# A scan that multiplies a third of its inputs anew: W_x of 22 of 64 steps from x' and row factors, the first two norms' powers apart in the first eight tiles, 11 warm-up rounds for 12

## The edit

W_x of a tile is wf_T times x', each column scaled by its token's factor of the last norm. The change names a list REDO of steps: of steps 19 to 51 those with (s - 18) not divisible by three, 22 in all. Their W_x is not loaded in the scan. In its place their factors, read back from `rs_rows` and split in two f32r parts, are spread over all partitions by two matmuls with a picking column; VectorE multiplies x' with them into the slot of W_x; TensorE adds wfs_T (wf_T with the batch norm's scale in it) times that and V times the state in one bank, and ScalarE reads that bank itself, with no VectorE step between. wfs_T is made in steps 2 to 8. The warm-up goes over 11 rounds for 12, while the last twelve steps of W_x are loaded early as before. In the first eight tiles of phase 1 the power of norm "0" is computed ahead of that of norm "1", in two instructions of four elements with waits of their own. The wait for the prepared key weights on TensorE moves from the start of phase 1 to its first use, and so does the preparation of the first norm's rows.

```diff
--- before.py
+++ after.py
@@ -21,13 +21,15 @@
     HB = key_d.shape[1] // C
     BLK = N // C
     SQ = 32
-    WARM = 12
+    WARM, TAIL = 11, 12
     TOL = 2.0 ** -21
     G = B
     PAIR_A, PAIR_B = 1, 4
     AHEAD = 10
     SLOTS = 18
+    REDO = [s for s in range(SLOTS + 1, L - TAIL) if (s - SLOTS) % 3]
     LN_EPS = 1e-5
+    FILL = 8
     LATE = 2
     BN_EARLY = 122
 
@@ -52,6 +54,7 @@
 
         ident = sb("ident", C)
         ones = sb("ones", C)
+        row_pick = sb("row_pick", len(REDO), f32r, rows=SQ + len(REDO))
         center = sb("center", C)
         neg_half = sb("neg_half", 2 * BLK)
         eps_a, eps_b = sb("eps_a", 2 * BLK), sb("eps_b", 2 * BLK)
@@ -71,7 +74,7 @@
         y2_hi, y2_lo = sb("y2_hi", N, f32r), sb("y2_lo", N, f32r)
 
 
-        tail = sb("tail", WARM * NC)
+        tail = sb("tail", TAIL * NC)
         ahead = sb("ahead", AHEAD * 2 * NC)
         arena = sb("arena", (SLOTS - AHEAD) * 2 * NC)
         arena_at = [0]
...
...
@@ -188,6 +193,10 @@
 
             return isinstance(base, int) and base + n == k
 
+        def filling(base, n):
+
+            return isinstance(base, int) and 0 <= base + n < FILL
+
         def later(base, n):
 
             return not isinstance(base, int) or base + n > 0
@@ -234,10 +243,28 @@
             return ahead[:, k * 2 * NC:(k + 1) * 2 * NC] if k < AHEAD else arena[:, (k - AHEAD) * 2 * NC:(k - AHEAD + 1) * 2 * NC]
 
         def wx_step(s):
-            return tail[:, (s - L + WARM) * NC:(s - L + WARM + 1) * NC] if s >= L - WARM else slot(s)[:, 0:NC]
+            return tail[:, (s - L + TAIL) * NC:(s - L + TAIL + 1) * NC] if s >= L - TAIL else slot(s)[:, 0:NC]
 
         def xp_step(s):
             return slot(s)[:, NC:2 * NC]
+
+
+        RP = SQ + len(REDO)
+        wf, diag, wfs_T = (value_T[:, k * C:(k + 1) * C] for k in range(3))
+        rse_rows = [ln0_rows[0:RP, t * N:(t + 1) * N] for t in range(TPS)]
+        rse_parts = [y2_hi[0:RP, :], y2_lo[0:RP, :]]
+
+        def rse_place(i):
+
+            return len(REDO) // 2 * (i % 2) + i // 2
+
+        def rse_spread(i, g):
+            bank = banks[4 + 2 * (i % 2) + g * CH // N]
+            return bank[:, g * CH % N:g * CH % N + CH]
+
+        def tail_due(s):
+
+            return 32 if s % SLOTS < AHEAD else 16
 
         def group(ap, g):
             return ap[:, g * CH:(g + 1) * CH]
@@ -297,11 +324,23 @@
             def load_xp(s):
                 sp.dma_start(xp_step(s), columns(xp_d, s)).then_inc(xp_in[s % SLOTS], 16)
 
+            def load_rows():
+
+                sp.wait_ge(rse_split, 1)
+                raw = rs_rows.rearrange("(n k c) -> n k c", k=2, c=N)
+                half = len(REDO) // 2
+                for r in range(2):
+                    for t in range(TPS):
+                        first = TPS * REDO[r] + t + PAIR_B
+                        rows = raw[first:first + 3 * TPS * (half - 1) + 1:3 * TPS, 1, :]
+                        for at in (0, SQ):
+                            sp.dma_start(rse_rows[t][at + r * half:at + (r + 1) * half, :], rows).then_inc(rse_raw, 16)
+
             def load_tail(s):
 
                 for k in range(TPS):
                     sp.wait_ge(wx_stored[k], 16 * (s + 1))
-                sp.dma_start(wx_step(s), columns(wx_d, s)).then_inc(tail_in[s - L + WARM], 16)
+                sp.dma_start(wx_step(s), columns(wx_d, s)).then_inc(wx_in[s % SLOTS], 16)
 
             load_and_store(0, 0)
             sp.dma_start(ln0_rows[:, :], ln0_rows_d).then_inc(rows_ready, 16)
@@ -319,8 +358,10 @@
                 if m < NT - 32 + 2 * AHEAD:
                     s = (m - NT + 32) // 2
                     load_xp(s) if m % 2 else load_wx(s)
+                if m == NT + 4:
+                    load_rows()
                 n = m - 10 - 3
-                if n % TPS == TPS - 1 and L - WARM <= n // TPS < L:
+                if n % TPS == TPS - 1 and L - TAIL <= n // TPS < L:
                     load_tail(n // TPS)
             for s in range((NT + 11 - 1 - 10 - 3 + 1) // TPS, L):
                 load_tail(s)
@@ -334,7 +375,7 @@
             for s in range(L):
                 sp.wait_ge(added, TPS * (s + 1))
                 sp.dma_start(columns(out, s), xp_step(s)).then_inc(out_done[s % 4], 16)
-                if s + SLOTS < L - WARM:
+                if s + SLOTS < L - TAIL and s + SLOTS not in REDO:
                     for g in range(G):
                         sp.wait_ge(z_mm[g], WARM + s + 1)
                     load_wx(s + SLOTS)
@@ -405,6 +446,8 @@
                     value(0)
                     wait(pe, hid_ok[1], base + n4 + 1)
                     value(1).then_inc(kva_mm, 1)
+                if is_tile(base, n3, 0):
+                    pe.wait_ge(dve_prep, 13)
                 if live(base, n3):
                     wait(pe, y2_hi_ok, base + n3 + 1)
                     wait(pe, y2_lo_ok, base + n3 + 1)
@@ -458,7 +501,6 @@
             pe.matmul(p_kv[:, HB:HB + 1], rec_wT, b2, start=True, stop=True)
             pe.matmul(p_hc[:, :], center[:, :], key_g, start=True, stop=True)
             pe.matmul(p_wx[:, 0:C], center[:, :], rec_g, start=True, stop=True).then_inc(pe_prep, 1)
-            pe.wait_ge(dve_prep, 13)
             phase1(pe, step)
 
             pe.wait_ge(t1_ok, NT)
@@ -477,10 +519,37 @@
                 for g in range(G):
                     pe.wait_ge(y_ok[g], w)
                     v_y(g, warm_y[g])
+            def spread(i):
+
+                if i > 1:
+                    pe.wait_ge(redo_ok, G * (i - 1))
+                for t in range(TPS):
+                    mm = pe.matmul(banks[4 + 2 * (i % 2) + t][:, :], row_pick[:, rse_place(i):rse_place(i) + 1].to_broadcast([RP, C]),
+                                   rse_parts[t], start=True, stop=True)
+                mm.then_inc(redo_mm, 1)
+
             for s in range(L):
+                if s == 2:
+                    pe.transpose(banks[6][:, 0:C], wf_T[:, :], ident[:, :]).then_inc(wf_turned, 1)
+                if s == 6:
+                    pe.wait_ge(diag_ok, 2)
+                    pe.matmul(banks[7][:, 0:C], wf[:, :], diag[:, :], start=True, stop=True).then_inc(wfs_mm, 1)
+                if s == REDO[0]:
+                    pe.wait_ge(wfs_ok, 1)
                 for g in range(G):
                     pe.wait_ge(y_ok[g], WARM + s)
-                    v_y(g, group(wx_step(s - 1), g) if s else first_y[g])
+                    y = group(wx_step(s - 1), g) if s else first_y[g]
+                    if s in REDO:
+                        pe.wait_ge(redo_ok, G * REDO.index(s) + g + 1)
+                        pe.matmul(banks[g][:, 0:CH], wfs_T[:, :], group(wx_step(s), g), start=True, stop=False)
+                        pe.matmul(banks[g][:, 0:CH], V_T, y, start=False, stop=True).then_inc(z_mm[g], 1)
+                    else:
+                        v_y(g, y)
+                if s + 4 in REDO:
+                    if s + 4 == REDO[0]:
+                        pe.wait_ge(rse_split, 2)
+                        pe.wait_ge(rse_cut, 2 * TPS)
+                    spread(REDO.index(s + 4))
 
             pe.wait_ge(agreed, 1)
             pe.transpose(banks[4][0:1, 0:C], agree_all[:, :], ident[:, :]).then_inc(flag_mm, 1)
@@ -520,6 +589,10 @@
                 dve.memset(triple[:, 0:1], float(BN_EARLY * N)).then_inc(bn_dve, 1)
                 dve.tensor_copy(triple[:, 1:2], bn_mv[:, 0:1]).then_inc(bn_dve, 1)
                 dve.tensor_scalar(triple[:, 2:3], bn_mv[:, 1:2], float(BN_EARLY * N), None, ALU.mult).then_inc(bn_dve, 1)
+
+            def prepare_rows():
+                dve.wait_ge(rows_ready, 16)
+                dve.tensor_scalar(g0_row, g0_row, KAPPA, None, ALU.mult).then_inc(dve_prep, 1)
 
             def prepare_products():
                 dve.wait_ge(weights_in, 16 * 5)
@@ -562,7 +635,10 @@
                     wait(dve, wx_ok, base + n10 + 1)
                     dve.bn_stats(bn_parts[:, bass.ds((base + n10) * 6, 6)], wx[n10 % 2]).then_inc(bn_ok, 1)
                 if live(base, n1):
-                    wait(dve, rs_a_ok, base + n1 + 1)
+                    if filling(base, n1):
+                        wait(dve, rs_0_ok, base + n1 + 1)
+                    else:
+                        wait(dve, rs_a_ok, base + n1 + 1)
                     wait(dve, xn_ok, base + n1)
                     dve.scalar_tensor_tensor(out=shift0[:, :], in0=means("0"), scalar=-1.0, in1=rs_a[n1 % 2][:, 0:BLK],
                                              op0=ALU.mult, op1=ALU.mult).then_inc(shift0_ok, 1)
@@ -612,6 +688,8 @@
                         wait(dve, var_a, base + n0)
                     wait(dve, shift0_ok, base + n0)
                     mean_var("0")
+                if is_tile(base, n0, 0):
+                    prepare_rows()
                 if first(base, n1):
                     prepare_products()
                 if live(base, n1):
@@ -638,8 +716,6 @@
 
             dve.wait_ge(pool_prep, 14)
```

(83 more changed lines are left out.)

## The program it belongs to

```python
x = x + conv_ref(_ln_c(x), ...)          # ln0, ln1, silu(y1) @ W_out, ln2, gated FFN with W_key, W_recep, W_value; twice, and out1 + out2
t = _to_tokens(x)                        # b, 16384 tokens, c
# _L0_ffn_ref(_ln_t(t), W, V, gamma, beta):
Wx = einsum('bti,hi->bth', x, W)
Wx = (flat - mean) * rsqrt(var + BN_EPS) * gamma + beta     # over all tokens
def step(yt, wx_t):
    yt = sigmoid(wx_t + yt @ V.T)
    return (yt, yt)
_, ys = lax.scan(step, y0, swapaxes(Wx, 0, 1))              # 16384 steps in a row
t = t + ys
```

## Where the time went without the edit

| | us |
|---|---|
| three executions, median (range) | 1552.2 (1551.92 to 1553.7) |
| the profiled execution: its time, its span | 1550.98, 1549.2 |
| first and last scan matmul with a state in `ahead` / `tail` (L473): step 1, step 63 | 1357.2, 1513.0 |
| PE busy, share of the span | 1439.3, 93% |
| DVE busy | 1354.0, 87% |
| ACT busy | 1334.8, 86% |
| POOL busy | 1131.6, 73% |
| mean granted clock of TensorE, in full speed | 0.988 |

### Its profile

How to read it: one execution, slowest core, us unless ns; L and a number is a source line. 1 busy time by engine, 2 the same in 40 slices (tenths; PEclk the granted TensorE clock), 3 DMA queues, 4 the chain that set the end, 5 groups by cost and what they waited for, 6 DMA issues and landing times.

```text
span 1549.2 us, 32885 instructions
## 1 busy us (share of the span) xinstructions
PE 1439.3 (93%) x6385; PEld 985.4 (64%) x6385; DVE 1354.0 (87%) x5717; ACT 1334.8 (86%) x2742; POOL 1131.6 (73%) x1053
## 2 busy tenths in 40 slices
PE   3999999999999999999999999999999999897570
PEld 2666666666666666666666666666666666575350
DVE  4899999999999999999999999999999987796473
ACT  3899999999999999999999999999999987596471
POOL 5777777777777777777777777777777773199875
PEclk9999999999999999999999999999999999999996
DMA  2354545555554455555545455666655544899999
GB/s 93 128 155 156 157 155 157 160 163 163 162 151 158 157 155 156 161 163 163 162 156 152 158 156 187 210 217 217 212 195 177 186 154 151 303 360 417 418 413 375
DMA packets 129324, 305.48 MB, mean 197 GB/s; under 512 B 21888, under 2 KB 22016, under 8 KB 129280
## 3 DMA queue, kind: packets, MB, share of 16 engines
q1 hardware_dynamic: 128560, 304.17, 59.2%
q10 hardware_dynamic: 720, 0.86, 0.2%
HBM read 203.75 MB, written 101.20 MB: 197 GB/s over the span
## 4 chain that ended last, share of the span: by engine, by line
PE 86%; DMA 5%; POOL 2%; issue 2%; ACT 1%; DVE 1%; SPq 0%; POOLq 0%; DVEq 0%; ACTq 0%
PE bank L392 28%; PE bank L371 11%; PE bank L376 10%; PE bank L378 10%; PE bank L377 9%; PE bank L383 7%; PE bank L442 7%; PE bank L473 4%; DMA out<-ahead 2%; DMA arena<-w_x 2%; DMA out<-arena 1%; POOL ahead L891 1%; ACT tail L802 1%; POOL rs_a L849 0%; DMA arena<-rs_rows 0%
## 5 line engine op out<-in xcount | busy, mean ns | idle before, releaser
L392 PE MATMUL bank<-arena,value_T 128*128 128x512 f32 x1024 | 481.4, 592 | 0.4 <-DVE arena L636 0.4
L860 POOL TENSOR_TENSOR arena<-arena,ln_rows 128x512 f32<-128x512 f32 x128 | 164.7, 1287 | 240.2 <-ACT arena L755 240.2
L505 DVE BATCH_NORM_STATS2 st<-arena 128x6 f32<-128x128 f32 x1536 | 317.2, 273 | 8.3 <-POOL arena L863 8.3
L376 PE MATMUL bank<-y_hi,key_lo 128*128 128x512 f32 x512 | 323.5, 632 | 0.0
L392 PEld LDWEIGHTS bank<-arena,value_T 128*128 128x128 f32 x1024 | 183.9, 190 | 134.2 <-issue 122.6
L371 PE MATMUL bank<-ident,arena 128*128 128x128 f32 x1536 | 232.8, 274 | 13.6 <-ACT arena L762 12.0
L755 ACT ACTIVATE arena<-arena,shift,rs_a 128x128 f32<-128x128 f32 x512 | 209.8, 482 | 21.2 <-DVE shift L567 19.1
L849 POOL TENSOR_TENSOR rs_a<-veps_a,neg_half 128x8 f32<-128x8 f32 x129 | 211.4, 1639 | 14.5 <-POOL veps_a L845 6.6
L876 POOL TENSOR_TENSOR rs_b<-veps_b,neg_half 128x8 f32<-128x8 f32 x130 | 214.2, 1648 | 10.3 <-POOL veps_b L868 0.2
L371 PEld LDWEIGHTS bank<-ident,arena 128*128 128x128 f32 x1536 | 187.8, 142 | 51.4 <-ACT arena L762 15.5
L762 ACT ACTIVATE arena<-arena,shift,rs_a 128x128 f32<-128x128 f32 x512 | 210.1, 483 | 4.4 <-DVE shift L581 4.4
(11 more groups left out here) (126 smaller groups left out, 2940.6 us busy)
## 6 DMA issues: line engine op xcount, KB each, us to landing
arena<-rs_rows SPq DMA_DIRECT2D x130, 512.0 KB, 4.9
arena<-in_x_t SPq DMA_DIRECT2D x128, 256.0 KB, 4.8
arena<-in_x_c SPq DMA_DIRECT2D x128, 256.0 KB, 5.2
x_prime<-arena SPq DMA_DIRECT2D x128, 256.0 KB, 2.1
w_x<-arena SPq DMA_DIRECT2D x128, 256.0 KB, 5.0
ahead<-x_prime SPq DMA_DIRECT2D x40, 512.0 KB, 7.0
out<-ahead SPq DMA_DIRECT2D x40, 512.0 KB, 7.3
ahead<-w_x SPq DMA_DIRECT2D x30, 512.0 KB, 10.0
```

The source lines that it names most:

```text
L376: pe.matmul(bank, lo, m_hi, start=True, stop=False)
L392: return pe.matmul(p_kv[:, :], value_T[:, j * C:(j + 1) * C], hid[j], start=(j == 0), stop=(j == HB - 1))
L505: s_ = dve.bn_stats(st[k][:, 6 * j:6 * j + 6], tile[:, j * C:(j + 1) * C])
```

## Forecast, written ahead of the run

It took TensorE to bound the scan and GpSimd's adds the end: about 5 us from the scan (1544.5 against 1549.2) and 4 from the fill, together 9 to 10. Expected 1542 us, 1533 to 1550, 0.84 for faster.

## On the chip

Change in run time: -0.23%.

The changed kernel takes 1548.0 us (median of 12 runs, 1545.0 to 1550.6) against 1551.5 us of the kernel before beside it (12 runs): ratio 0.9977, 95% interval 0.9968 to 0.9986. So it is faster by 0.23%, 3.5 us, where 9 to 10 us were forecast. The profiled execution took 1546.8 us, its span is 1545.0 us against 1549.2.

What follows compares the result with a forecast made beforehand.

Steps and rivals of the forecast that it cites:

- the fill: First tiles of phase 1: half-width power, started without waiting for the second norm, saves 4 us; first full tiles' matmuls start earlier.
- The change of bound: Scan: three steps, two redone, cost TensorE 10.0 us and the queues 8.8, so TensorE becomes the bound.
- the two matmuls that spread a step's factors: Each redone scan step: two added TensorE matmuls, put at 0.46 us.
- The other matmuls of a redone step: Scan on TensorE: the usual 1.82 us plus four more f32 matmuls, another 1.82 us.
- A plain step: Scan on TensorE: 8 matmul rows a step, 1.82 us.
- The term for VectorE's early work: Early scan steps: VectorE, nearly full, gets the row splits and first two scalings; 6 us of delay added.
- The end: After GpSimd's adds end at 1539.5, store and exit bring 1544.5 us against 1549.2.
- The adds: From step 52 GpSimd's adds set the end: 2 x 1.37 us a step, 32.5 us for twelve, to 1539.5.
- The first rounds of the chain of a tile: Fill: half-width power saves 1.9 us in each of two rounds and 0.6 in the next ones.
- Step 52: Scan: starts near 1504 us, after 166.6 us of steps and 6 us of VectorE delay.
- the start of step 0: Scan: one warm-up round less lets step 0 start near 1353.4 us.

## Looking back

### Why the forecast of 9 to 10 us came out as 3.5 us

**The main cause: the new scan asks more of TensorE than it takes off the queues.** It gained nothing, and all of the gain is the fill's. With the fill's part of the change alone the kernel took 1548.2 us (ratio 0.9968, interval 0.9954 to 0.9981), with all of it 1548.0 us (ratio 0.9977, 0.9968 to 0.9986). The new scan takes 22 loads of 512 KB off the queues, 27.7 us of their time, and puts 54.6 us of matmuls on TensorE: 22 times 1.82 us for the extra four pairs and 0.66 us for the spread. TensorE had some 43 us idle there (179.9 us from its first to the end of its last scan matmul, less 75 rounds and steps of 1.82). So the bound passed from the queues to TensorE and went past the balance: with half of the redone steps (11 of 22) the kernel took 1534.1 us, ratio 0.9873. Had the queues still been the limit, 11 more loads would have made it slower by 14 us.

**The change of bound was forecast rightly, its size was not: this is the step that failed.** The forecast put three steps at 10.0 us of TensorE against 8.8 us of the queues, and gave the scan a gain of 5 us. Three steps took 10.34 us. The largest failed term is the two matmuls that spread a step's factors, put at 0.46 us. 0.23 us each is the pace of f32r matmuls of 512 columns in phase 1, as the chain of waits of the changed kernel has it there:

```profile
600.52 0.23 PE bank L417
600.75 0.23 PE bank L418
```

The spread took 0.66 us on that chain, 0.20 more in each of 22 steps, 4.4 us in all. The weights of these matmuls are one column broadcast to 128, and the trace does not say which part of the 0.66 us is due to that. Two smaller misses cancelled by luck. The other matmuls of a redone step were put at twice 1.82 us, 3.64, and took 3.65: seven pairs ran faster than put, at 0.43 us each, and the first pair behind the spread took 0.63 us. A plain step between redone ones takes TensorE 1.73 us, not 1.82, which is the pace of the early steps, in which TensorE also waits some 0.26 us a step for ScalarE; so three steps were off by 0.3 us and not by 0.4.

**The term for VectorE's early work was nearly right in size, wrong in make-up.** 6 us were put for the splits of the row factors in two parts and the first scalings of x' by them. From step 1 to step 6 the scan took 15.6 us for the 9.1 us of five plain steps, 6.5 us more; steps 6 to 15 ran at 1.84 us each, and the scalings, which read one operand from PSUM and take 0.42 us each beside GpSimd's adds, cost nothing that the chain shows. The stall is two casts and two subtractions, 5.8 us of VectorE, that take 2.2 us when GpSimd is idle. Moved into VectorE's wait ahead of the warm-up, they cost nothing: 1541.5 us, ratio 0.9927, and 5.8 us less from step 1 to the end. So this stall reaches the end in full. That it would have vanished under the queues in the scan before is argued and was not run. The stall has a second price that the profile of the changed kernel happens not to show. In the three other profiled kernels that kept it, TensorE's granted clock, at full speed in step 1, fell to 0.50, the lower of its two levels (1.2 GHz), after TensorE had stood idle for 3.1 us ahead of step 4, and from step 1 to step 6 they took 16.5, 17.3 and 17.3 us. In the changed kernel it stood idle as long, and the clock stayed up.

**The end was left out.** The forecast let the last store follow GpSimd's last add and put 5 us from there to the end. The adds were in fact faster than put, 32.4 us from the start of step 52 to the end of the last one for 35.5. But the comparison of the warm-up states, which before was done 24 us ahead of the end, has lost that cover: it ends at 1543.1 us and the span 1.9 us later, 7.4 us after the last add in all. The comparison is a difference, its square, a threshold and a reduction on VectorE, and one of its instructions does not end until GpSimd's adds are over. In the changed kernel that is the first of the four subtractions of 256 columns, 9.83 us where the next three take 0.41 us each. With one of their operands in PSUM all four took 0.42 us, and the square behind them 9.03 us for 1.22; with the square on ScalarE too, the threshold took 7.44 us for 0.69. Only then was the time just clear of the change's: 1545.1 us, ratio 0.9949 (0.9936 to 0.9963), with 2.8 us less from the start of the comparison to the end of the span (14.1 for 16.9). So what binds at the end is VectorE's comparison, of which all that stands behind the held instruction has to follow GpSimd's last add; the traces put 2 to 3 us on it.

The Trainium skill, page "SBUF — State Buffer", section "Who interferes with whom", says that a VectorE instruction with two SBUF inputs contends with a GpSimd instruction that reads SBUF, and one in a two-port mode, which a cast or a tensor_scalar may enter, contends with GpSimd too, while a tensor_reduce does not. The traces agree on each: 9.83 us for the first subtraction against 0.42 with one operand in PSUM; 0.86 and 1.48 us against 0.41 for the casts; 7.44 against 0.69 us for the threshold; and 1.22 us for the reduction, beside the adds in the kernel before as behind them in the changed one.

**The fill was forecast at 4 us and brought about that, by other steps.** The first scan matmul starts 4.6 us earlier in the profile of the changed kernel and 3.2 us earlier in that of the fill's part alone. The first rounds of the chain of a tile were to save 1.9, 1.9 and then 0.6 us each, of which the first two alone make 3.8 and four rounds 5.0; that the sum came near is partly luck. By the starts of the first norm's power they changed like this: the first power itself starts 2.4 us earlier, as VectorE no longer waits for the norm's rows ahead of its first statistics, which I had not counted; the first round takes 5.9 us for 8.1; the second takes 9.7 for 8.1, as VectorE stands in it waiting for TensorE's prepared weights (with the fill's part alone that wait was 0.57 us and the round 7.8); the next two 7.7 for 8.4. The first two powers in the timeline of GpSimd after:

```profile
5.97 1.03 POOL L964 TENSOR_TENSOR rs_a<-veps_a,neg_half 128x4 f32<-128x4 f32 x1
...
11.87 1.02 POOL L964 TENSOR_TENSOR rs_a<-veps_a,neg_half 128x4 f32<-128x4 f32 x1
```

and the wait in the second round:

```profile
17.91 0.17 DVE L608 COPY hid_bias<-bank 128x5 f32<-128x5 f32 x1 [1.85 <-PE bank L503]
```

**The sum by terms, in spans.** The forecast's terms amount to an end at 1540.5 us (1544.5 less the fill's 4), 8.7 us before that of the kernel before, and not to the 9 to 10 us it named; measured was 1545.0 us, 4.2 us before. Step 52 started at 1505.2 us for 1500, 5.2 later: 4.4 for the spread matmuls, 0.5 for VectorE's early work, 0.3 for the start of step 0 and 0.8 for steps 6 to 18, less 1.0 for the shorter plain steps between redone ones (0.2 is rounding). The adds took 3.1 us less: the forecast's 32.5 us for the adds and its end at 1539.5 leave 3.0 us between that it did not name, and 2.9 us is what passes from the start of step 52 to its first add; the adds themselves took 29.5 us. Their 1.37 us was a mean over adds that took turns with the comparison in the kernel before (1.52 us each) and adds ahead of it (1.27 us each). From the last add to the end it took 2.4 us more than put. That makes the span's 1545.0.

**What stays open.** How much of the scan's net zero is the warm-up round that was left out was not tried alone; a round is 1.82 us of TensorE, by which the redone steps would by themselves cost about 2 us. The warm-up also varies among kernels with the same code there (21.7 to 22.6 us for ten rounds and step 0), with the granted clock: it stood near 0.50 until about 1334 us in the changed kernel, which took 22.6 us, and until about 1332 in the one with the splits moved, which took 21.7. So that figure is no better than a microsecond. Numbers of redone steps other than 22 and 11 were not run, nor 11 of them together with the splits moved.

### What to carry to other kernels

When work is moved from a full engine or queue to one with idle time, add the idle time up first (here 43 us) and move only as much as balances the two: 22 steps at 2.48 us went past it, and 11 of them made the kernel 1.0% faster than all 22. Then ask again what was hidden under the old bound: the final comparison cost nothing while the queues were full (it was done 24 us ahead of the end), and binds the end afterwards; small instructions on VectorE in the first steps reached the end in full, 5.8 us. Place such work where GpSimd is idle, or give an instruction with two operands in SBUF one of them in PSUM: beside GpSimd's back-to-back adds the casts and splits took two to four times as long, and one instruction of the comparison waited 7 to 10 us until the adds were over. And read a group's durations apart before reasoning on its mean: 2.77 us was one subtraction of 9.83 us and three of 0.41.

### What the runs showed of the hardware

- A run of GpSimd adds in SBUF (1.27 us each, back to back) can hold one VectorE instruction until the whole run is over. A subtraction of 256 columns, 0.42 us with an operand in PSUM, took 9.83 us, the square of 1,024 columns 9.03 us for 1.22 and the threshold of 1,024 columns 7.44 us for 0.69; they ended 0.3 to 1.1 us after the last add. In the kernel before the two engines took turns: the subtractions took 0.68 and 1.48 us, the square 2.17, the threshold 1.64, and an add beside them 1.52 on average. So which of the two happens is not fixed by the instructions; what decides it these runs don't show.
- A GpSimd power instruction of 4 elements a partition takes 1.01 to 1.03 us, one of 8 takes 1.65: half the width saves 0.6 us of the 1.65, and two halves cost 0.4 us more than the whole.
- Two f32r matmuls of 54 rows and 512 columns with a broadcast column as weights take 0.66 us together on the chain, where those of phase 1, with 128 rows and plain weights, go at 0.23 us each. The first pair of f32 matmuls of 256 columns behind them takes 0.63 us for 0.43.
- The stall of TensorE in steps 2 to 4, with the same 3.1 us of idleness ahead of step 4 in four kernels, was followed by a fall of the granted clock from 1.00 to 0.50 in three of their profiles and not in the fourth, and cost them 0.9 to 1.7 us more by step 6.
